# A Mamba block beside a top-2 expert layer on eight cores: z products per arriving token tile, and TensorE transposes in place of transposing transfers

## The chip, the cores and the metric

The kernel runs on the 8 cores of one Trainium2 chip. Each core takes one of eight sequences (2048 tokens of 1024 values); the cores share no data. The time is the device time of the slowest core in microseconds. A change is judged by that time against the kernel before.

## The reference, cut to what matters

```
xn = layernorm(x)                                # 2048 x 1024 on a core
z, xBC, dt = split(xn @ in_proj)                 # 2048 + 2304 + 32 columns
xBC = silu(causal_conv4(xBC)); x_part, B, C = split(xBC)
state = exp(A dt) state + (x_part dt) B;  y = state C     # scan over tokens, 32 heads of 64
g = (y + x_part D) * silu(z);  g = g * rsqrt(mean(g*g) + eps) * norm_w
moe = sum over the top 2 of 8 experts of w_e * (xn @ E_e)
out = x + g @ out_proj + moe
```

## The kernel before, in words

Every engine has a program of its own, written out in order, and waits on semaphores. The work falls into three stages.

**Stage 1, normalisation and projections.** The tokens come in 16 tiles of 128 (`XR`). DVE takes each tile's mean and variance (`stats`, L1225 to L1228), GpSimd (POOL) makes the reciprocal deviation and shift (`rstd_of`, `shift_of`), ACT normalises (`normalise`, L1063), and for tiles 8, 10, 12 and 14 GpSimd does it (L679). TensorE turns each normalised tile (`xn_transpose`, L773), ACT or DVE copies it out of PSUM into `XN`, and eight small products give dt and the gate (`dt_gate`, L786). 36 x units follow (`x_proj`, L805): 18 column blocks of 128 (B, C and 16 of x) by two halves of the tokens, 16 matmuls each. ACT copies a unit out twice (`x_out`, L1087 and L1090), DVE applies three taps of the convolution (`x_conv`, L1238), ACT applies silu and SP stores x rows, feature by token, to `sxd`. 64 z products (`z_proj`, L826) of 8 matmuls each, 16 token tiles by 4 blocks of 512 columns, stand between the units as `z_after` says: none before unit 2, then one after each unit, two after each from unit 8 on, two more at the end. `z_proj(u)` waits until the z product two before has been read out by ACT, behind the silu of an earlier unit. At units 7 to 18 DVE also does the routing of the experts: `dt_first`, `top_two`, `dt_second`, `positions`, four `one_hot` groups (L1367 to L1392) and `ids_out`. TensorE's `slot_ids(g)` (L871), after units 15 to 18, needs `one_hot(g)`, which DVE does after the convolution of unit 13+g.

**Stage 2, experts.** 39 slots of 128 gathered tokens: an indirect DMA fetches the rows (`XST`), TensorE turns them (L914), ACT copies, 16 matmuls multiply by the expert's weights (L934), DVE scales (`YST`, L1454), SP stores.

**Stage 3, scan.** 16 chunks of 128 tokens. TensorE forms new states (`p_half`, L969, L974) and outputs (`y_half`, L993, L999), turns the gated result (`y_transpose`, L1012) and multiplies by the output weights (`out_proj`, L1031, 32 matmuls). The chunk's x rows, token by feature, come in `SX` by a transposing DMA from `sxd` (`chunk_x`, L542); B, token by feature (`BTM`), by one transposing DMA (L577). DVE multiplies them by the decays (`decay_x`) and by D (`skip_x`), updates the state (L1482), scales, gates and sums.

DMAs are issued by SP (queue 1) and by GpSimd (queue 0; all that change f32 to bf16 are here: weights `WT`, `WZ`, `WE`). The room of the expert weights `WE` first holds `XR`, `XNT` and eight `WT` tiles; GpSimd issues two rows of `WE` after each x unit from unit 4 on.

The wait which later parts speak of, in `z_proj` before:

```
                if u >= 8:
                    e.wait_ge(z_ev, u - 1)
```

Of the kernel before, what the change touches and what calls it, by code (L numbers as in the profile page):

```python
# [27 lines left out]
G_AFTER = [4, 7, 10, 13]  # L28
NXU = 36
NZU = 64  # L30

# [51 lines left out]
def transpose_uses():  # L83
    r = Ring()
    for c in range(8):
        r.add(("xn", c))
    for n in range(NXU):
        if n < 8:
            r.add(("xn", 8 + n))
        if n == 11:  # L90
            r.add(("seg", 0))
            r.add(("seg", 1))
        if n == 12:
            r.add(("rank", 0))
        if n == 15:
            r.add(("ids", 0))
    for s in range(NSLOT):
        r.add(("slot", s))
        if s in G_AFTER:
            r.add(("g", G_AFTER.index(s)))  # L100
    return r


def build_nc():
# [23 lines left out]
    with ExitStack() as top:  # L128
# [9 lines left out]
        wt_ld = [sem("wt_ld%d" % i) for i in range(8)]  # L138
# [7 lines left out]
        xn_pool = sem("xn_pool")  # L146
        xn_tr = sem("xn_tr")
        xn_ev = sem("xn_ev")
        xn_evd = sem("xn_evd")
# [9 lines left out]
        btm_ld = sem("btm_ld")  # L159
        z_mm = sem("z_mm")  # L160
        z_ev = sem("z_ev")
        z_st = [sem("z_st%d" % i) for i in range(4)]
# [30 lines left out]
        sx_ld = [sem("sx_ld%d" % i) for i in range(3)]  # L193
# [100 lines left out]
        WT = [at("WT%d" % i, NK * 128, BF16, room(i, 4)) for i in range(8)]  # L294
# [58 lines left out]
        YST = [at("YST%d" % i, D, BF16, p + i * 4096) for i in range(2)]  # L353
# [23 lines left out]
        SX = rooms("SX", 3, DI, BF16, SXO)  # L377
        SZ = rooms("SZ", 3, DI, BF16)
        DTX = rooms("DTX", 2, DI, BF16, [WZO, XSTO])
        XD = rooms("XD", 2, DI, BF16, [WZO + 4096])  # L380
# [66 lines left out]
        def wt_of(ft):  # L447

            return ft % 8, ft // 8 + 1

        def z_bank(u):

            return u % 2 if u >= 6 else 0
# [10 lines left out]
        def prog_sync(e):  # L464
# [18 lines left out]
            def all_stored():  # L483
                for i in range(4):
                    e.wait_ge(sx_st[i], 16 * 8)
                for i in range(4):
                    e.wait_ge(z_st[i], 16 * 16)

            def store_tokens(c):
                if c < 8:  # L490
                    e.wait_ge(xn_act, c + 1)
                elif c % 2:
                    e.wait_ge(xn_act, 8 + (c - 7) // 2)
                else:
                    e.wait_ge(xn_pool, (c - 6) // 2)
# [6 lines left out]
            for c in range(1, 8):  # L502
# [4 lines left out]
            for c in range(8, NCH):  # L507
                tokens(c)
            for c in range(10):
                store_tokens(c)  # L510
            for n in range(NXU + 1):
                if n < 6:
                    store_tokens(10 + n)
# [22 lines left out]
            def chunk_x(c):  # L536
                b = c % 3
                if c == 2:
                    e.wait_ge(e_mm, NSLOT)
                if c >= 3:  # L540
                    e.wait_ge(xd, c - 2)
# [34 lines left out]
            all_stored()  # L576
            e.dma_start_transpose(out=v3(BTM[:], NCH), in_=BFM[:]  # L577
                                  ).then_inc(btm_ld, 16)
            for s in range(NSLOT):
                if s < 16:  # L580
                    out_weights(s)
                if s == 24:
                    chunk_x(0)
                    chunk_x(1)
                slot_out(s)
            chunk_z(0)
            chunk_x(2)
# [1068 lines left out]
```

## Time and profile before

| what | us |
|---|---|
| median of 3 runs | 653.54 |
| lowest, highest | 650.47, 655.76 |
| profiled execution, slowest core (4), span | 650.7 |
| spans of the eight cores | 643.1 to 650.7 |

The profiled execution has its span as its only listed time; the span stands 2.84 us under the median of the timed runs. On a row of the profile PE is TensorE's matmuls, PEld its weight loads, DVE is VectorE, ACT ScalarE, POOL GpSimd, SPq the queue of SyncE. A row of the timeline has start, duration, engine, line, operation, destination<-source, and in brackets the idle time before it with what ended it. Matmuls overlap, so the time of one is read from start to start.

### The profile page before, as it was taken

Reading aid. Unit: us, or ns where it says so; the run is one execution under the profiler, and the core shown is the slowest. Engines: PE = TensorE matmul, PEld = TensorE weight load, DVE = VectorE, ACT = ScalarE, POOL = GpSimd, SP = SyncE. Lnnn points to the kernel's source line nnn. Section 1 sums busy time; section 2 is a strip of 40 time slices with the busy share of each in tenths; the row PEclk is TensorE's granted clock in tenths of the full one; section 3 lists DMA queues with packets and bytes.
Section 4 is the critical chain, followed back from the end, with each engine's and each line's share of the span. In section 5 each row is a group of like instructions: output and inputs, shape, how many; then the busy total and the mean of one; then the engine's idle time right before and its main releaser. Section 6 shows DMA issues by size and latency. Waiting matters only on the chain.

```text
span 650.7 us, 11239 instructions; the slowest of 8 cores (643.1 to 650.7 us)
## 1 busy us (share of the span) xinstructions
PE 600.2 (92%) x3374; PEld 293.9 (45%) x3374; DVE 419.3 (64%) x454; ACT 336.4 (52%) x420; POOL 192.7 (30%) x244
## 2 busy tenths in 40 slices
PE   1856989999999999997999999999699999999997
PEld 0523534445444444443555555554244444444443
DVE  4449777599965645643333333335789898998984
ACT  3745769665466566564455522221454445454452
POOL 3569613111122210032222222220424334243330
PEclk9978989999999999999999999999799999999999
DMA  8998599999999998457998747552899999999973
GB/s 234 248 232 255 114 181 178 189 185 192 182 214 169 172 181 194 129 133 165 265 301 249 251 141 156 172 127 100 228 184 193 252 219 232 209 238 264 190 211 123
DMA packets 88488, 127.74 MB, mean 196 GB/s; under 512 B 41776, under 2 KB 50224, under 8 KB 87920
## 3 DMA queue, kind: packets, MB, share of 16 engines
q1 hardware_dynamic: 69200, 82.63, 46.9%
q0 software_dynamic: 19232, 44.39, 40.9%
q8 instruction: 32, 0.52, 0.3%
q14 instruction: 24, 0.20, 0.1%
HBM read 104.27 MB, written 39.58 MB: 221 GB/s over the span
## 4 chain that ended last, share of the span: by engine, by line
PE 68%; DVE 12%; DMA 6%; DVEq 5%; issue 4%; ACT 3%; SPq 1%; another core or an unknown queue 0%; ACTq 0%; POOLq 0%
PE PA L934 20%; PE PZ L1031 13%; PE PA L805 12%; PE PZ L826 12%; DVE ACC L1238 6%; DMA XR<-x 5%; PE PT L914 3%; PE PA L999 2%; PE PA L974 2%; PE PA L969 2%; PE PA L993 2%; PE PT L1012 1%; DVE S L1482 1%; DVEq L1519 1%; ACT ACC L1090 1%
## 5 line engine op out<-in xcount | busy, mean ns | idle before, releaser
L1238 DVE SCALAR_TENSOR_TENSOR ACC<-XB,CF,ACC 128x1024 f32<-128x1024 bf16 x108 | 139.2, 1290 | 66.7 <-ACT ACC L1090 61.2
L934 PE MATMUL PA<-WE,XTT 128*128 x624 | 141.1, 379 | 1.8 <-ACT XTT L1176 1.6
L805 PE MATMUL PA<-XN,WT 128*128 128x512 bf16 x576 | 135.0, 388 | 1.1 <-ACT XN L1069 0.6
L826 PE MATMUL PZ<-WZ,XN 128*128 128x512 bf16 x512 | 119.4, 386 | 0.4 <-ACT ZST L1107 0.3
L1454 DVE TENSOR_SCALAR YST<-PA,WSL 128x1024 bf16<-128x1024 f32 x39 | 50.1, 1284 | 104.1 <-PE PA L934 91.2
L1031 PE MATMUL PZ<-WOUT,GTT 128*128 128x512 bf16 x512 | 113.1, 379 | 1.0 <-ACT GTT L1199 0.9
L934 PEld LDWEIGHTS PA<-WE,XTT 128*128 128x128 bf16 x624 | 59.6, 98 | 66.8 <-issue 2.6
L805 PEld LDWEIGHTS PA<-XN,WT 128*128 128x128 bf16 x576 | 57.0, 100 | 70.7 <-issue 7.8
L1176 ACT COPY XTT<-PT 128x1024 bf16<-128x1024 bf16 x39 | 39.5, 1012 | 84.0 <-PE PT L914 84.0
L826 PEld LDWEIGHTS PZ<-WZ,XN 128*128 128x128 bf16 x512 | 50.1, 99 | 61.4 <-issue 4.1
L1031 PEld LDWEIGHTS PZ<-WOUT,GTT 128*128 128x128 bf16 x512 | 50.0, 98 | 61.6 <-issue 1.9
L653 POOL DMA_INDIRECT XST<-xnd,IDX x39 | 38.1, 978 | 125.2 <-PE PT L914 91.8
L1192 ACT CAST YB<-PA 128x1024 bf16<-128x1024 f32 x32 | 32.4, 1012 | 53.9 <-PE PA L999 53.9
L623 POOL DMA_DIRECT2D WE<-we x64 | 34.3, 542 | 84.8 <-PE PA L805 84.1
L1204 ACT ACTIVATE SQJ<-GG 128x2048 bf16<-128x2048 bf16 x16 | 30.6, 1912 | 42.4 <-DVE GG L1503 42.4
L1090 ACT ACTIVATE ACC<-PA,CF 128x1024 f32<-128x1024 f32 x36 | 43.8, 1215 | 0.0
L1100 ACT ACTIVATE SXF<-ACC 128x1024 bf16<-128x1024 f32 x32 | 34.0, 1061 | 13.5 <-DVE ACC L1238 13.3
L1482 DVE TENSOR_TENSOR S<-PA,WST 128x1024 bf16<-128x1024 f32 x30 | 36.6, 1220 | 4.7 <-PE PA L974 3.6
L1087 ACT CAST XB<-PA 128x1024 bf16<-128x1024 f32 x36 | 36.4, 1012 | 0.0
L1107 ACT ACTIVATE ZST<-PZ 128x512 bf16<-128x512 f32 x64 | 35.3, 599 | 0.5 <-DMA szd<-ZST 0.5
L1199 ACT COPY GTT<-PT 128x1024 bf16<-128x1024 bf16 x32 | 32.5, 1018 | 1.2 <-PE PT L1012 1.2
L773 PE MATMUL PT<-CB,XNT 128*128 128x128 bf16 x128 | 12.3, 253 | 21.8 <-ACT XNT L1063 13.6
(145 smaller groups left out, 614.2 us busy)
## 6 DMA issues: line engine op xcount, KB each, us to landing
WE<-we POOLq DMA_DIRECT2D x64, 256.0 KB, 9.4
ysd<-YST SPq DMA_DIRECT2D x39, 256.0 KB
XR<-x SPq DMA_DIRECT2D x16, 512.0 KB, 17.7
szd<-ZST SPq DMA_DIRECT2D x64, 128.0 KB, 8.4
sxd<-SXF SPq DMA_DIRECT2D x32, 256.0 KB, 7.1
WOS<-wo SPq DMA_DIRECT2D x16, 512.0 KB
SZ<-szd SPq DMA_DIRECT2D x16, 512.0 KB
XC<-x SPq DMA_DIRECT2D x16, 512.0 KB, 9.1
```

The lines of the kernel that those rows point to most:

```text
L653: e.indirect_dma_start(out=XST[s % 3][:], out_offset=None, in_=xnd, in_offset=bass.IndirectOffsetOnAxis(ap=IDX[:, s:s + 1], axis=0)).then_ ...
L805: li = e.matmul(PA[:, (n % 2) * 1024 + j * 512: (n % 2) * 1024 + (j + 1) * 512], WT[b][:, k * 128:(k + 1) * 128], XN[:, k * L + half * D + ...
L826: li = e.matmul(PZ[:, b * 512:(b + 1) * 512], XN[:, k * L + c * 128:k * L + (c + 1) * 128], WZ[blk % 2][:, k * 512:(k + 1) * 512], start=( ...
L934: li = e.matmul(PA[:, (s % 2) * 1024 + j * 512: (s % 2) * 1024 + (j + 1) * 512], XTT[s % 2][:, k * 128:(k + 1) * 128], WE[k][:, bass.ds(fi ...
L1031: li = e.matmul(PZ[:, j * 512:(j + 1) * 512], GTT[c % 2][:, k * 128:(k + 1) * 128], WOUT[:, k * D + j * 512: k * D + (j + 1) * 512], start ...
L1087: e.copy(XB[b][:, 4:1028], ps).then_inc(xb_ev, 1)
L1090: e.activation(ACC[b][:], ps, AF.Identity, scale=CF[:, C_CW + ft * 4:C_CW + ft * 4 + 1], bias=CF[:, C_CB + ft:C_CB + ft + 1]).then_inc(acc ...
L1107: e.activation(ZST[u % 4][:], PZ[:, z_bank(u) * 512:(z_bank(u) + 1) * 512], AF.Silu).then_inc(z_ev, 1)
L1176: e.copy(XTT[s % 2][:], tpb(("slot", s), True)).then_inc(st_ev, 1)
L1238: li = e.scalar_tensor_tensor(ACC[b][:], XB[b][:, 4 - t:1028 - t], CF[:, C_CW + ft * 4 + t:C_CW + ft * 4 + t + 1], ACC[b][:], ALU.mult, AL ...
L1454: e.tensor_scalar(YST[s % 2][:], PA[:, (s % 2) * 1024:(s % 2 + 1) * 1024], WSL[:, s:s + 1], None, ALU.mult).then_inc(e_ev, 1)
L1482: e.tensor_tensor(v3(S[(c + 1) % 2][:, sl], 32), v3(PA[:, 0:1024], 32), mid(WST[:, c * NH:(c + 1) * NH], 32, NH), ALU.mult).then_inc(s_new, 1)
```

## The change

Stage 1 opens with the z products of block 0: `dt_gate(c)`, `z_proj(c)` and the transpose of tile c+2, so that 16 z products stand before the first x unit. The x units follow in the order of column block, both halves at a time, with 42 z products spread over the 36 units, and 6 at the end. ACT normalises all 16 tiles, DVE copies all 16 transposed tiles. GpSimd issues the first z weights ahead of everything, stores the first 16 z results itself, and `WT` has 4 buffers instead of 8. The expert rows start after the last tile is normalised, two per x unit. In stage 2 TensorE turns B (two groups of 8 transposes, after slots 17 and 20) and the x rows of chunks 0 and 1 (four groups, `XT_AFTER`); in stage 3 the x rows of chunk c+3 are turned in the middle of `out_proj(c)`, and ACT copies them to `SX`. x rows are loaded untransposed for two chunks at a time (`XF`).

```diff
+BT_AFTER = [17, 20]
+XT_AFTER = [25, 27, 29, 31]
+NZL = 6
+NWT = 4
 def unit(n):
-    if n < 16:
-        return n % 8, n // 8
-    return 8 + (n - 16) // 2, (n - 16) % 2
+    return n // 2, n % 2
 def z_after(n):
-    return 6 + 2 * (n - 7) if n >= 8 else max(n - 1, 0)
+    return NCH + (NZU - NZL - NCH) * (n + 1) // NXU
...
 # SyncE
-            def chunk_x(c):
...
-                e.dma_start_transpose(
-                    out=v3(SX[b][:], 1), in_=sxd[:, c * 128:(c + 1) * 128]
-                ).then_inc(sx_ld[b], 16)
+            def pair_x(p):
...
+                e.dma_start(
+                    out=v3(XF[b][:], 16),
+                    in_=sxd.rearrange("(a q) t -> q a t", q=128)[
+                        :, :, p * 256:(p + 1) * 256]
+                ).then_inc(xf_ld[b], 16)
-            all_stored()
-            e.dma_start_transpose(out=v3(BTM[:], NCH), in_=BFM[:]
-                                  ).then_inc(btm_ld, 16)
...
 # GpSimd
+            def store_z(u):
+                e.wait_ge(z_ev, u + 1)
+                e.dma_start(out=szd[u, :, 0:512], in_=ZST[u % 4][:]
+                            ).then_inc(z0_st[u % 4], 16)
+            e.dma_start(out=WDG[:], in_=d["wdg"]).then_inc(wdg_ld, 16)
+            z_weights(0)
+            for c in range(NCH):
+                if c >= 5:
+                    store_z(c - 5)
                 rstd_of(c)
                 shift_of(c)
...
+                if c == 8:
+                    proj_weights(0)
+                if c == 12:
+                    z_weights(1)
+                if c == 14:
+                    proj_weights(1)
...
-                e.tensor_scalar(XNT[c][:], XR[c][:], MV[:, 2 * c:2 * c + 1],
-                                RSTD[:, c:c + 1], ALU.subtract, ALU.mult
-                                ).then_inc(xn_pool, 1)
...
 # TensorE
-            for c in range(8):
+            for c in range(4):
                 xn_transpose(c)
                 if c >= 1:
                     dt_gate(c - 1)
-                if c == 4 or c == 5:
-                    x_proj(c - 4, [0])
+            for c in range(NCH):
+                if c >= 3:
+                    dt_gate(c)
+                z_proj(c)
+                if c == 2:
+                    xn_transpose(4)
+                if 3 <= c < NCH - 2:
+                    xn_transpose(c + 2)
...
+            def x_transpose(c, h):
+                b, nth = xf_of(c // 2)
+                e.wait_ge(xf_ld[b], 16 * nth)
...
+                for j in range(8):
+                    o_ = (h * 8 + j) * 256 + c % 2 * 128
+                    li = e.transpose(dst[:, j * 128:(j + 1) * 128],
+                                     XF[b][:, o_:o_ + 128], ident)
+                li.then_inc(x_tr, 1)
...
+                    if k == 8 and j == 0 and c + 3 < NCH:
+                        x_transpose(c + 3, 0)
+                        x_transpose(c + 3, 1)
...
 # ScalarE
-            for c in range(8):
-                if c < 7:
-                    normalise(c + 1)
-                xn_out(c)
+            for c in range(NCH):
+                normalise(c)
+                if c >= 3:
+                    z_out(c - 3)
+            dt_out(0)
+            for u in range(NCH - 3, NCH):
+                z_out(u)
+            dt_out(1)
...
+            def sx_out(c, h):
+                e.wait_ge(x_tr, 2 * c + h + 1)
...
+                e.copy(SX[c % 2][:, h * 1024:(h + 1) * 1024], src
+                       ).then_inc(sx_ev, 1)
...
 # VectorE
                 if s == 35:
                     decay_x(0)
-                    skip_x(0)
                 if s == 37:
                     decay_x(1)
+            skip_x(0)
```

TensorE's order at the start of the program, before (PT holds transposes, PZ and PA products; the number behind `XNT` or `WT` names a buffer):

```order
L773 MATMUL PT<-CB,XNT_109 128x128 x8
L786 MATMUL PZ<-WDG,XN 128x40 x8
L773 MATMUL PT<-CB,XNT_110 128x128 x8
L786 MATMUL PZ<-WDG,XN 128x40 x8
L805 MATMUL PA<-XN,WT_98 128x512 x8
L773 MATMUL PT<-CB,XNT_111 128x128 x8
```

and after the change:

```order
L775 MATMUL PT<-CB,XNT_105 128x128 x8
L786 MATMUL PA<-WDG,XN 128x40 x8
L818 MATMUL PZ<-WZ_160,XN 128x512 x24
L775 MATMUL PT<-CB,XNT_106 128x128 x8
L786 MATMUL PA<-WDG,XN 128x40 x8
L818 MATMUL PZ<-WZ_160,XN 128x512 x8
L775 MATMUL PT<-CB,XNT_107 128x128 x8
```

Half an x unit behind tile 4 gave way to three z products behind tile 3, and one z product then stands with each tile.

TensorE's order at units 13 to 16, where `slot_ids` (HOTV, HOTP) waits for DVE, before:

```order
L805 MATMUL PA<-XN,WT_103 128x512 x16
L826 MATMUL PZ<-WZ_165,XN 128x512 x16
L805 MATMUL PA<-XN,WT_104 128x512 x16
L826 MATMUL PZ<-WZ_165,XN 128x512 x16
L805 MATMUL PA<-XN,WT_105 128x512 x16
L826 MATMUL PZ<-WZ_165,XN 128x512 x16
L871 MATMUL PT<-HOTV_158,HOTP_156 128x200 x8
```

and after:

```order
L802 MATMUL PA<-XN,WT_100 128x512 x16
L818 MATMUL PZ<-WZ_161,XN 128x512 x8
L802 MATMUL PA<-XN,WT_101 128x512 x16
L818 MATMUL PZ<-WZ_160,XN 128x512 x8
L802 MATMUL PA<-XN,WT_101 128x512 x16
L818 MATMUL PZ<-WZ_160,XN 128x512 x8
L863 MATMUL PT<-HOTV_154,HOTP_152 128x200 x8
```

Each unit has 8 z matmuls behind it where it had 16.

TensorE's order in a chunk of the scan, before:

```order
L999 MATMUL PA<-DTX_185,GT 128x512 x2
L1031 MATMUL PZ<-WOUT,GTT_208 128x512 x32
L969 MATMUL PA<-S_200,CB 128x512 x2
```

and after:

```order
L1025 MATMUL PA<-DTX_183,GT 128x512 x2
L1059 MATMUL PZ<-WOUT,GTT_206 128x512 x16
L926 MATMUL PT<-CB,XF_174 128x128 x16
L1059 MATMUL PZ<-WOUT,GTT_206 128x512 x16
L995 MATMUL PA<-S_198,CB 128x512 x2
```

16 transposes of x rows now divide the output product.

## Rows read from the trace of the kernel before

**Rows 1.** The page: busy time, share of the span, instructions

```profile
PE 600.2 (92%) x3374; PEld 293.9 (45%) x3374; DVE 419.3 (64%) x454; ACT 336.4 (52%) x420; POOL 192.7 (30%) x244
```

**Rows 2.** Timeline of PE, the start

```profile
9.96 1.01 PE L773 MATMUL PT<-CB,XNT 128*128 128x128 bf16 x8 [9.96 <-ACT XNT L1063]
...
22.14 3.57 PE L805 MATMUL PA<-XN,WT 128*128 128x512 bf16 x8 [0.45 <-DMA WT<-wx]
...
51.22 0.61 PE L773 MATMUL PT<-CB,XNT 128*128 128x128 bf16 x8 [2.13 <-POOL XNT L679]
51.67 0.36 PE L786 MATMUL PZ<-WDG,XN 128*128 128x40 bf16 x8
51.87 1.89 PE L826 MATMUL PZ<-WZ,XN 128*128 128x512 bf16 x8
```

**Rows 3.** Timeline of DVE, the start: statistics of tiles 0, 1, 8 and 11

```profile
5.18 0.69 DVE L1225 BATCH_NORM_STATS2 BST<-XR 128x6 f32<-128x512 f32 x1 [5.18 <-DMA XR<-x]
...
9.08 0.70 DVE L1225 BATCH_NORM_STATS2 BST<-XR 128x6 f32<-128x512 f32 x1 [2.33 <-DMA XR<-x]
...
28.08 0.69 DVE L1225 BATCH_NORM_STATS2 BST<-XR 128x6 f32<-128x512 f32 x1 [4.66 <-DMA XR<-x]
...
42.57 0.69 DVE L1225 BATCH_NORM_STATS2 BST<-XR 128x6 f32<-128x512 f32 x1 [3.08 <-DMA XR<-x]
```

**Rows 4.** Loads of z weights: landing times of all four, the first slowest

```profile
DMA to landing us min/median/max: 11.3/12.1/16.0
```

**Rows 5.** The chain in order of time, PE from unit 8 on

```profile
93.70 3.64 PE PA L805 x16
97.35 3.45 PE PZ L826 x16
100.80 3.45 PE PA L805 x16
```

**Rows 6.** Timeline of DVE, routing between the convolutions

```profile
93.06 0.17 DVE L1269 TENSOR_SCALAR ANEG<-ANEG 128x32 f32<-128x32 f32 x1
...
99.88 4.01 DVE L1238 SCALAR_TENSOR_TENSOR ACC<-XB,CF,ACC 128x1024 f32<-128x1024 bf16 x3
...
107.61 4.00 DVE L1238 SCALAR_TENSOR_TENSOR ACC<-XB,CF,ACC 128x1024 f32<-128x1024 bf16 x3
...
133.88 0.16 DVE L1325 COPY NCNT<-PT 128x8 f32<-128x8 f32 x1
...
138.68 4.00 DVE L1238 SCALAR_TENSOR_TENSOR ACC<-XB,CF,ACC 128x1024 f32<-128x1024 bf16 x3
...
147.51 4.00 DVE L1238 SCALAR_TENSOR_TENSOR ACC<-XB,CF,ACC 128x1024 f32<-128x1024 bf16 x3
```

**Rows 7.** Timeline of PE, slots 0, 1 and 2

```profile
300.12 3.70 PE L934 MATMUL PA<-WE,XTT 128*128 x16 [1.56 <-ACT XTT L1176]
306.14 0.61 PE L914 MATMUL PT<-CB,XST 128*128 128x128 bf16 x8 [2.31 <-DMA XST<-xnd,IDX]
...
311.05 1.24 PE L934 MATMUL PA<-WE,XTT 128*128 x5
```

**Rows 8.** Windows of stages 1 and 3: busy PE, PEld, DVE, ACT, POOL; clock, DMA share, GB/s

```profile
97.00:121.00 24.00, 24.00 (x113) 10.89 (x112) 16.84 (x28) 19.19 (x27) 6.91 (x13) 1.00 1.05 175
480.00:500.00 20.00, 20.00 (x106) 9.53 (x105) 18.06 (x18) 10.49 (x11) 5.99 (x5) 1.00 1.18 202
```

**Rows 9.** The chain in order of time, scan: output products of chunks 0 and 13, transposes

```profile
469.99 6.91 PE PZ L1031 x32
478.62 0.89 PE PT L1012 x16
...
621.02 6.91 PE PZ L1031 x32
```

**Rows 10.** Timeline of DVE, one chunk of the scan: state update to state update

```profile
489.32 1.22 DVE L1482 TENSOR_TENSOR S<-PA,WST 128x1024 bf16<-128x1024 f32 x1
...
501.39 1.22 DVE L1482 TENSOR_TENSOR S<-PA,WST 128x1024 bf16<-128x1024 f32 x1
```

More of the change, by code:

```diff
@@ L100, in transpose_uses @@
             r.add(("g", G_AFTER.index(s)))
+        if s in BT_AFTER:
+            r.add(("bt", BT_AFTER.index(s)))
+        if s in XT_AFTER:
+            r.add(("xt", XT_AFTER.index(s)))
     return r
@@ L137, in build_nc @@
         wdg_ld = sem("wdg_ld")
-        wt_ld = [sem("wt_ld%d" % i) for i in range(8)]
+        wt_ld = [sem("wt_ld%d" % i) for i in range(NWT)]
         wz_ld = [sem("wz_ld%d" % i) for i in range(2)]
@@ L158, in build_nc @@
         sx_st = [sem("sx_st%d" % i) for i in range(4)]
-        btm_ld = sem("btm_ld")
+        bt_tr = sem("bt_tr")
+        bt_ev = sem("bt_ev")
         z_mm = sem("z_mm")
         z_ev = sem("z_ev")
+        z0_st = [sem("z0_st%d" % i) for i in range(4)]
         z_st = [sem("z_st%d" % i) for i in range(4)]
@@ L192, in build_nc @@
         wo_cast = sem("wo_cast")
-        sx_ld = [sem("sx_ld%d" % i) for i in range(3)]
+        xf_ld = [sem("xf_ld%d" % i) for i in range(3)]
+        x_tr = sem("x_tr")
+        sx_ev = sem("sx_ev")
         sz_ld = [sem("sz_ld%d" % i) for i in range(3)]
@@ L293, in build_nc @@
               for i in range(NCH)]
-        WT = [at("WT%d" % i, NK * 128, BF16, room(i, 4)) for i in range(8)]
+        WT = [at("WT%d" % i, NK * 128, BF16, room(i, 4)) for i in range(NWT)]
         XNT = [at("XNT%d" % i, D, BF16, room(i % 8, 6 + i // 8))
@@ L352, in build_nc @@
         ACC = [at("ACC%d" % i, D, F32, p + i * 4096) for i in range(2)]
-        YST = [at("YST%d" % i, D, BF16, p + i * 4096) for i in range(2)]
+        YST = [at("YST%d" % i, D, BF16, p + i * 2048) for i in range(2)]
+        DTXO = p + 4096
         p += 8192
@@ L501, in prog_sync @@
                         ).then_inc(id_ld, 16)
-            for c in range(1, 8):
+            for c in range(1, NCH):
                 tokens(c)
@@ new lines, in prog_gpsimd @@
+                if c == 12:
+                    z_weights(1)
+                if c == 14:
+                    proj_weights(1)
+            for u in range(NCH - 5, NCH):
+                if u == NCH - 3:
+                    proj_weights(2)
+                    proj_weights(3)
+                store_z(u)
+            e.wait_ge(xn_act, NCH)
+            for n in range(NXU + 1):
+                if n >= 1:
+                    e.wait_ge(xh_mm, n)
+                if n % 2 == 0 and NWT <= n // 2 + 3 < 18:
+                    proj_weights(n // 2 + 3)
+                if n == 3:
@@ L795, in x_proj @@
                 e.wait_ge(wt_ld[b], 16 * nth)
+                if n == 1:
+                    e.wait_ge(dl_ev, 2)
                 if n >= 2:
                     e.wait_ge(acc0, n - 1)
-                if half == 0:
-                    e.wait_ge(xn_ev, 4 * (parts[-1] + 1))
-                else:
-                    e.wait_ge(xn_ev, 12)
-                    e.wait_ge(xn_evd, 4)
                 for k in range(NK):
-                    for j in parts:
+                    for j in range(2):
                         li = e.matmul(
@@ L875, in slot_ids @@
                 li.then_inc(ids_mm, 1)
-            for c in range(8):
+            for c in range(4):
                 xn_transpose(c)
@@ L1409, in ids_out @@
                                 ).then_inc(ids_ev, 1)
-            for c in range(12):
-                stats(c)
+            for c in range(NCH + 2):
+                if c < NCH:
+                    stats(c)
+                if c >= 2:
+                    xn_out(c - 2)
             e.wait_ge(cf_ld, 16)
@@ L1442, in products_out @@
                         e.wait_ge(sx_st[i], 16 * 8)
-                    for i in range(4):
-                        e.wait_ge(z_st[i], 16 * 16)
+                    for u in range(NZU - 4, NZU):
+                        z_stored(e, u)
                 e.tensor_tensor(v3(GT[:, q4 * 512:(q4 + 1) * 512], 4),
```

263 lines of the change are left out of this document (119 added, 144 removed).

## The prediction

> **What bounds the kernel now.** Read the page's busy times first: PE has matmuls in flight for 92% of the span, DVE 64%, ACT 52%, GpSimd 30% [rows 1]. So an edit counts where it adds work to PE or lets PE wait. Then the timeline of the start: PE's first transpose comes at 9.96, and until the last tiles are in it works in pieces, here with a wait of 2.13 for a tile that GpSimd normalised [rows 2]. DVE's statistics show the pace of the tiles: 3.9 us between the first two, and 14.5 us for three tiles between 28.08 and 42.57, while the weights of x and z come in beside them [rows 3]. From 93.70 on PE works without a gap worth naming: 3.45 us for 16 matmuls of 512 columns [rows 5]. Twenty-eight x units and 58 z products are left there. In units: 28 x 3.45 + 58 x 1.727 = 196.8; the segment sums, ranks, four `slot_ids` and two slot transposes are some 7.1 by their starts (they stand in both kernels and cancel). The sum ends at 297.6, and slot 0 starts at 300.12 [rows 7], so stage 1 is bound by PE's own work from unit 8 on, plus 2 us. Everything that DVE does for the routing is hidden there, since a unit with its two z products gives it 6.9 us. Slot 2, the first in steady state, starts at 311.05 after a wait of 2.31 for a gather [rows 7]. In the scan PE and DVE run nearly level: thirteen chunks from 469.99 to 621.02 are 11.62 us each [rows 9].
>
> The sum below is made against the span of 650.7, which is 2.84 under the median of the runs; the difference found is put on the median.
>
> **Part 1, the start.** Four pieces on PE per token tile are wanted: a transpose (51.22 to 51.67: 0.45), the dt and gate product (0.20) and a z product of 8 matmuls (half of 3.45: 1.73) [rows 2, 5]. When does the first z product start? It needs the first z weights, 2 MB in f32, and tile 3. The weights are now issued at about 2 us. In the kernel before the slowest such load took 16.0 us, with others in flight, and the quickest 11.3 [rows 4], so they land between 13 and 18. While they come, tiles come slower than alone: at 4.8 us a tile as between 28.08 and 42.57 at worst, tile 3 would be there at 19.6; at the 3.9 of the first two, at 16.9 [rows 3]. I take 17 to 18, since the load is off by then. From tile 0's statistics to its transpose it takes 4.8 (5.18 to 9.96) [rows 2, 3], then a transpose and a dt product: z 0 starts at about 23. PE's work from there is 16 z (27.6), 12 transposes (5.4), 13 dt products (2.6), and 1.7 for a first z at the low clock (8 matmuls took 3.57 at 22.14 and 1.89 at 51.87 [rows 2]): 37.3. Tiles do not bound this: once the z weights are in, the remaining 12 tiles have 2.35 us each, against the 4.8 with five casting loads around and at most 3.9 alone, and the window from 10 us on will carry little but them; that is a choice between the rows, and 4.8 is the bad end. DVE's share is two statistics of 0.69 [rows 3], their summary and a copy of about as much, and so about level with PE; ACT's a normalisation and a silu. I add 1.2 for the z stores: they stand in GpSimd's queue behind the second z weights, and `z_out(12)` needs the store of z 8. The first x unit then starts at T0 = 61.5, bounds 58 and 72.
>
> In one sentence by itself: the Trainium skill (DMA: Bandwidth & Descriptors, Queues, rings and completion order) says that each DMA engine takes turns between the queue rows that have work, packet by packet. With equal turns the z weights would halve the tiles' rate and tile 3 would be there at about 16, and T0 at 60.5; the rows say less than half for the tiles (4.8 against at most 3.9, with DVE's own pace hiding the quick end), and they go into the sum.
>
> **Part 2, the units.** At T0 PE has left 36 x (124.3), 48 z (82.9) and the same 7.1: 214.3. Before, 203.9 was left at 93.70. Now the waits. A unit carries 1.17 z products: 5.47 us where it was 6.9. DVE needs 4.0 for a convolution. Its extras are `dt_first` and `top_two` 6.8 (93.06 to 99.88), `dt_second` 3.7 (103.9 to 107.61), `positions` 4.8 (133.88 to 138.68), and a unit with `one_hot` takes 8.83 (138.68 to 147.51) [rows 6]. Put unit 7 at 0. PE alone has unit 15's z done at 52.8. DVE starts convolution 7 at 5.75 and is never idle but for the segment sums: 9.8, 16.6, conv 8 at 20.7, 24.4, conv 11 at 36.5, conv 12 at 42.4, positions 47.2, then the four groups at 56.0, 64.9, 73.7 and 82.5. `slot_ids(0)` waits to 56.0 (+3.2), and the three behind it run in step with DVE, 8.83 for PE's 6.2, so that PE leaves unit 18 at 83.3 where its own work is 71.8: a stall of 11.5 us which was hidden before. After that DVE has 1.4 us per unit to spare. At the end the six z products cover the last convolution, silu, store and gather: `z_proj(60)` waits 2.0 for ACT behind silu 35, and the waits of 1.56 and 2.31 [rows 7] go, since slot 1's successor is ready 4 us ahead. T(1) ends at T0 + 214.3 + 11.5 + 2.0 = T0 + 227.8; slot 0, a transpose, slot 1, a transpose (7.8) and 0.5 of start-up bring slot 2 to T0 + 236.1 = 297.6. Before: 311.05. **Gain 13.4.**
>
> The DMA load: an x unit now has two expert rows (1 MB of f32), half an x weight tile, a store of 256 KB and z stores of 150 KB, 1.87 MB in 5.47 us, 342 GB/s counted at the source. The window 97 to 121 moved 175 GB/s counted at the destination with a share of 1.05, thus full [rows 8]; with three fifths of that casts, 280 at the source. So a backlog of 0.25 MB per unit builds up. An x weight tile is issued six units (33 us) ahead of its use, and the 11.5 us of stall lets the queue catch up; I price it at nothing. Uncovered it would cost about one us per unit behind unit 20, 10 us.
>
> **Part 3, the slots.** Two groups of B and four of x rows, 8 transposes each, 0.45: **+2.7** on a full PE. ACT and DVE copy in their idle time. The transposing DMA of B goes; PE did not wait for it.
>
> **Part 4, the scan.** `skip_x(0)` moves behind the last slot on DVE, which the last slot's output and the first product cover but for 0.3. Sixteen transposes took 0.89 [rows 9], and each of thirteen chunks gets that: full price 11.6. What is hidden? PE's work in a chunk is 8 + 8 matmuls (3.45), 0.89 and 6.91 = 11.25, to 12.14 now. DVE's circle, when PE is in time, was 12.07 (489.32 to 501.39) [rows 10], and the mean of PE and DVE together 11.62 [rows 9]. The 0.37 that PE waited per chunk is taken up; I take 12.2 per chunk, 13 x 0.58 = **+7.5**, bounds 0 (DVE sets the pace alone) and 11.6. What the transposing loads took from the DMA engines (share 1.18 in 480 to 500 [rows 8]) was waited for by nobody on the path, so their going gives 0. The Trainium skill (Advanced Engine Details and Errata, X-Bar Transpose (TRN2)) says that transposing DMAs are as fast as plain ones; that speaks against the change as my row does, with nothing won by their going; a price above plain would only matter if something waited.
>
> **Sum.** -13.4 + 2.7 + 0.3 + 7.5 = -2.9: 650.7 goes to 647.8, the median of 653.54 to 650.6; I say 651.
>
> **Rivals.** *The start runs late (slower).* Store of z 8 stands behind 2 MB of z weights issued at about 45.5. If that load takes the 16.0 of [rows 4], it lands at 61.5, an x weight tile behind it later, and the stores of z 10 and 11 after that; z 16 and the dt results, on which unit 1 waits, come at 70 to 72. T0 is in effect 71, 9.5 later: 660.5. It decides from a landing of about 57 on. For: the queue is in order and xnd stores load it. Against: the quick end, 11.3, lands at 56.8. *The routing stall is smaller and the scan's transposes lie under DVE (faster).* If DVE sets the scan's pace, 4 of the 7.5 go, and with T0 at 58, 3.5 more: 643.5. For: in the scan PE waited 0.37 per chunk. Against: 12.14 is above all that DVE needs. *The x weights come late.* 10 us at the full price above: 661. For: demand above what the window moved. Against: 33 us of lead.
>
> **Numbers.** My forecast 0.47, the late start 0.17, the hidden scan 0.28, the late weights 0.08. A measurement of this kernel tells about 1% from no change, 6.5 us: faster is below 647. The forecast's own spread, 645 to 657, gives 0.1 to faster and 0.03 to slower; faster 0.33, within 0.44, slower 0.23. The range 638 to 664 holds the cases but for some 2 in 10.
>
> **What would show it.** Right: the first x unit at 58 to 65; PE waiting at `slot_ids` for DVE, four times, 3 us each; unit 7 to 18 in 83 us; slot 2 at 294 to 301; scan chunks of 12.1 to 12.4 with PE's idle time nearly gone. Wrong: tiles reaching DVE later than every 2.4 us behind tile 4, ACT waiting for z stores near 55, units waiting for x weights, chunks of 11.6 or 12.5.

## The result, and the profile after

| | before | after |
|---|---|---|
| median of the timed runs on one chip, us | 654.54 | 669.03 (668.28 to 684.15, 4 runs) |
| slowest core's span in the profile, us | 650.7 | 666.7 |
| mean span of the eight cores, us | 646.7 | 664.9 |

The 684.15 is from a run in which two cores had a lower granted clock and longer spans; the ratios here leave such runs out.

The change makes the kernel slower: ratio 1.0233, 95% interval [1.019, 1.0276]. That it is slower is clear; whether by more or less than 2% is not. The prediction of 651.0 (638 to 664) missed.

The page after, busy time of each engine, answers to [rows 1]: PE is busy 13.5 us longer, and its share stays at 92% only because the span grew.

```profile
PE 613.7 (92%) x3646; PEld 308.4 (46%) x3646; DVE 428.4 (64%) x468; ACT 359.5 (54%) x444; POOL 169.4 (25%) x260
```

The timeline of PE, the start (against [rows 2]). z 0 starts at 25.45, two of the later products wait for ACT to read out the one two before (`ZST`), and the first x unit starts at 70.95:

```profile
25.45 4.90 PE L818 MATMUL PZ<-WZ,XN 128*128 128x512 bf16 x14
...
47.34 1.89 PE L818 MATMUL PZ<-WZ,XN 128*128 128x512 bf16 x8
...
50.92 1.89 PE L818 MATMUL PZ<-WZ,XN 128*128 128x512 bf16 x8 [1.05 <-ACT ZST L1131]
...
64.92 3.57 PE L818 MATMUL PZ<-WZ,XN 128*128 128x512 bf16 x8 [3.93 <-ACT ZST L1131]
...
68.59 2.53 PE L818 MATMUL PZ<-WZ,XN 128*128 128x512 bf16 x8
70.95 3.62 PE L802 MATMUL PA<-XN,WT 128*128 128x512 bf16 x16
```

ACT's timeline says who holds the z buffers: ACT itself waited for the store of the product four before, twice, first for z 4's and then for z 8's.

```profile
50.18 0.60 ACT L1131 ACTIVATE ZST<-PZ 128x512 bf16<-128x512 f32 x1 [1.76 <-DMA szd<-ZST]
...
64.17 0.60 ACT L1131 ACTIVATE ZST<-PZ 128x512 bf16<-128x512 f32 x1 [4.25 <-DMA szd<-ZST]
```

And the DMA view of 50.5 to 52 gives the landing time of the store of z 8, issued at 51.33 behind the second z weights (49.71, landed after 13.7). The store before it (z 7, issued before those weights) took 6.9:

```profile
szd<-ZST POOLq DMA_DIRECT2D x1, 128.0 KB, 12.8
```

The windows around that wait (busy PE, PEld, DVE, ACT, POOL; clock, DMA share, GB/s). Behind the second wait the granted clock is 0.51, which is the lower level of 1.2 GHz: two z products take 3.57 and 2.53 us where one took 1.89.

```profile
55.00:60.00 5.00, 4.93 (x49) 2.78 (x48) 2.02 (x4) 3.16 (x4) 3.31 (x8) 1.00 1.04 149
60.00:65.00 5.00, 0.89 (x17) 0.84 (x18) 0.78 (x2) 0.83 (x3) 0.00 (x0) 0.81 0.90 259
65.00:70.00 5.00, 5.00 (x20) 1.95 (x20) 0.00 (x0) 1.25 (x4) 2.17 (x4) 0.51 0.73 160
```

The routing, PE's timeline. Four waits for DVE at `slot_ids`, in step, as forecast, and one for a z buffer earlier (ACT was late behind DVE's routing). Behind the first two waits shown here the work runs at the lower clock (0.53 in 138 to 141, 0.50 in 169 to 172): a z product takes 3.56 for 1.89, an x unit 5.22 for 3.62.

```profile
138.16 3.56 PE L818 MATMUL PZ<-WZ,XN 128*128 128x512 bf16 x8 [3.16 <-ACT ZST L1131]
...
168.31 0.97 PE L863 MATMUL PT<-HOTV,HOTP 128*128 128x200 bf16 x8 [2.43 <-DVE HOTV L1429]
169.07 5.22 PE L802 MATMUL PA<-XN,WT 128*128 128x512 bf16 x16
...
177.16 0.85 PE L863 MATMUL PT<-HOTV,HOTP 128*128 128x200 bf16 x8 [1.15 <-DVE HOTV L1429]
...
185.99 0.85 PE L863 MATMUL PT<-HOTV,HOTP 128*128 128x200 bf16 x8 [1.08 <-DVE HOTV L1429]
...
194.82 0.85 PE L863 MATMUL PT<-HOTV,HOTP 128*128 128x200 bf16 x8 [1.34 <-DVE HOTV L1429]
```

Slots 0 to 2, PE's timeline (against [rows 7]). The two waits of before are gone, but slot 2 starts at 309.87, only 1.2 us ahead:

```profile
302.07 3.62 PE L955 MATMUL PA<-WE,XTT 128*128 x16
305.53 0.61 PE L935 MATMUL PT<-CB,XST 128*128 128x128 bf16 x8
...
309.87 2.32 PE L955 MATMUL PA<-WE,XTT 128*128 x10
```

The last slots, PE's timeline. This is new: a wait for a gather, one put down to ACT behind it, and 9.04 us for 32 matmuls that take 7.07 at the full clock.

```profile
452.31 1.01 PE L935 MATMUL PT<-CB,XST 128*128 128x128 bf16 x8 [2.62 <-DMA XST<-xnd,IDX]
455.00 9.04 PE L955 MATMUL PA<-WE,XTT 128*128 x32 [1.68 <-ACT XTT L1196]
```

DVE's timeline of the same place: DVE scales a slot's product into `YST`, which has two buffers, and here it waited for the store that empties one. TensorE may start a slot's product only when DVE has done the one two before, so a late store can hold PE as a late gather does.

```profile
452.82 1.28 DVE L1494 TENSOR_SCALAR YST<-PA,WSL 128x1024 bf16<-128x1024 f32 x1 [9.49 <-DMA ysd<-YST]
```

The DMA issues of 425 to 450: the gathers (`XST`), the second x pair (`XF`) and the slots' stores (`ysd`) all land late. The gather issued at 411.0 took 3.9, those issued at 427.5, 431.4, 435.3 and 439.2 took 8.2, 9.7, 9.2 and 12.9. The pair was issued at 436.0, when the first of these four had landed (435.7), so it can't be the reason for that one.

```profile
ysd<-YST SPq DMA_DIRECT2D x5, 256.0 KB, 9.3
XF<-sxd SPq DMA_DIRECT2D x1, 1024.0 KB, 15.9
XST<-xnd,IDX POOLq DMA_INDIRECT x4, 9.4
```

The scan, the chain in order of time (against [rows 9]): thirteen chunks from 479.47 to 637.50, 12.16 each.

```profile
479.47 3.53 PE PZ L1059 x16
483.01 0.89 PE PT L926 x16
483.90 3.45 PE PZ L1059 x16
...
637.50 6.91 PE PZ L1059 x32
```

For the experiments I read four marks in PE's timeline of each core and take the mean of eight: A, the first x unit; B, the transpose of slot 2; C, the first output product of the scan; D, the last one. They separate the stages, and a mean of eight does not rest on one core's gather. The kernel before has its first x unit among the tiles, so it has no A.

| kernel | A | A to B | B to C | C to D | mean span |
|---|---|---|---|---|---|
| before | - | (B at 302.5) | 164.7 | 169.1 | 646.7 |
| after | 70.6 | 234.4 | 172.3 | 177.1 | 664.9 |
| `e_ring` | 63.9 | 234.2 | 173.8 | 177.1 | 659.4 |
| `e_late` | 63.8 | 241.6 | 172.1 | 177.6 | 665.6 |
| `e_spread` | 71.2 | 231.1 | 173.0 | 177.0 | 662.7 |
| `e_pair27` | 71.9 | 234.9 | 171.8 | 177.0 | 666.0 |
| `e_pad` | 71.1 | 234.5 | 166.4 | 177.2 | 659.6 |
| `e_onet` | 70.8 | 234.8 | 172.7 | 166.9 | 655.6 |
| `e_oldscan` | 71.3 | 234.5 | 165.5 | 168.9 | 651.0 |
| `f_all` | 63.4 | 230.3 | 167.4 | 176.9 | 648.4 |
| `g_all` | 63.0 | 230.4 | 166.3 | 177.1 | 647.2 |
| `f_old` | 63.3 | 230.2 | 166.0 | 169.1 | 639.3 |
| `g_old` | 63.1 | 230.1 | 163.8 | 168.7 | 636.4 |

After against before: B is 2.5 later, B to C costs 7.6 more, C to D 8.0 more. All ratios below are to the kernel before.

### The profile page after: what moved, and what is told of

The parts are those of the page before. It is cut to its first block, busy times and chain, and to the rows that moved or that the text cites. A ratio compares the mean times of both kernels' runs of the same rounds, so it can differ in the third digit from the quotient of the medians.

```text
span 666.7 us, 11902 instructions; the slowest of 8 cores (662.5 to 666.7 us)
## 1 busy us (share of the span) xinstructions
PE 613.7 (92%) x3646; PEld 308.4 (46%) x3646; DVE 428.4 (64%) x468; ACT 359.5 (54%) x444; POOL 169.4 (25%) x260
## 4 chain that ended last, share of the span: by engine, by line
PE 75%; DMA 9%; DVE 8%; issue 3%; DVEq 2%; ACT 2%; POOL 1%; SPq 0%; ACTq 0%; POOLq 0%
PE PA L955 19%; PE PZ L1059 17%; PE PA L802 13%; PE PZ L818 11%; DVE ACC L1275 4%; DMA szd<-ZST 3%; PE PT L935 3%; DMA XR<-x 2%; PE PT L926 2%; PE PA L1019 2%; PE PA L1025 2%; DMA XST<-xnd,IDX 2%; PE PA L995 2%; PE PA L1000 2%; PE PT L1037 2%
## 5 line engine op out<-in xcount | busy, mean ns | idle before, releaser
L955 PE MATMUL PA<-WE,XTT 128*128 x624 | 142.9, 383 | 1.7 <-ACT XTT L1196 1.7
L818 PE MATMUL PZ<-WZ,XN 128*128 128x512 bf16 x512 | 124.8, 392 | 11.2 <-ACT ZST L1131 11.1
L802 PE MATMUL PA<-XN,WT 128*128 128x512 bf16 x576 | 131.8, 382 | 0.0
L1059 PE MATMUL PZ<-WOUT,GTT 128*128 128x512 bf16 x512 | 115.4, 379 | 0.9 <-ACT GTT L1233 0.9
L1131 ACT ACTIVATE ZST<-PZ 128x512 bf16<-128x512 f32 x64 | 37.3, 594 | 21.2 <-PE PZ L818 15.1
L1207 ACT COPY SX<-PT 128x1024 bf16<-128x1024 bf16 x32 | 31.0, 1016 | 25.8 <-PE PT L926 25.8
L1519 DVE TENSOR_TENSOR S<-PA,WST 128x1024 bf16<-128x1024 f32 x30 | 36.6, 1221 | 10.2 <-PE PA L1000 10.2
L1093 ACT ACTIVATE XNT<-XR,NB,RSTD 128x1024 bf16<-128x1024 f32 x16 | 19.8, 1239 | 24.5 <-POOL NB L654 24.5
```

The costliest lines, as they stand in the source:

```text
L802: li = e.matmul(PA[:, (n % 2) * 1024 + j * 512: (n % 2) * 1024 + (j + 1) * 512], WT[b][:, k * 128:(k + 1) * 128], XN[:, k * L + half * D + ...
L818: li = e.matmul(PZ[:, b * 512:(b + 1) * 512], XN[:, k * L + c * 128:k * L + (c + 1) * 128], WZ[blk % 2][:, k * 512:(k + 1) * 512], start=( ...
L955: li = e.matmul(PA[:, (s % 2) * 1024 + j * 512: (s % 2) * 1024 + (j + 1) * 512], XTT[s % 2][:, k * 128:(k + 1) * 128], WE[k][:, bass.ds(fi ...
L1059: li = e.matmul(PZ[:, j * 512:(j + 1) * 512], GTT[c % 2][:, k * 128:(k + 1) * 128], WOUT[:, k * D + j * 512: k * D + (j + 1) * 512], start ...
L1131: e.activation(ZST[u % 4][:], PZ[:, u % 2 * 512:(u % 2 + 1) * 512], AF.Silu).then_inc(z_ev, 1)
L1519: e.tensor_tensor(v3(S[(c + 1) % 2][:, sl], 32), v3(PA[:, 0:1024], 32), mid(WST[:, c * NH:(c + 1) * NH], 32, NH), ALU.mult).then_inc(s_new, 1)
```

## The experiments

### `e_ring`: the start's stores get eight more buffers

```diff
+        ZX = [at("ZX%d" % i, 512, BF16, room(4 + i // 2, 4) + i % 2 * 1024)
+              for i in range(8)]
...
-                if u >= 4:
-                    z_stored(e, u - 4)
+                if 12 <= u < NCH:
+                    e.wait_ge(z0_st[u % 12], 16)
+                elif u >= NCH:
+                    z_stored(e, u - 4)
```

> The changed kernel with 12 buffers for the first 16 z results instead of 4, so that no z result waits for a store that stands in GpSimd's queue behind the second block of z weights. Theory 1 (the store of z 8 and z 9 behind those 2 MB of weights held the start): the waits of 1.1 and 3.9 us near 50 and 64 us and the low clock behind the second go, the first x unit starts at 62 to 64 instead of 70.95, and the time falls by 6 to 9 us, to about 661. Rival (the token tiles set the start, the waits for ACT only show it): first x unit at 69 or later, the time within 2 us of 669.

Ratio 1.0112 [1.0046, 1.0178]. PE's waits at 50.92 and 64.92 are gone and its last products before the first x unit run at 1.89 each. A falls by 6.7 us and nothing else moves but B to C, which grows by 1.5 (the late slots wait more there). The z 8 store took even longer, 16.2 us, in this profile, and nobody waited for it. So the store's delay cost time only through the ring of four. On the mean of eight the stores' waits and what came with them cost those 6.7 us.

### `e_late`: the same ring, the weights behind the stores

```diff
-                if c == 12:
-                    z_weights(1)
...
                 if u == NCH - 3:
+                    z_weights(1)
                     proj_weights(2)
```

> The changed kernel, still with 4 z buffers, in which GpSimd issues the second block of z weights (1 MB read, after tile 12 in the change) only behind the store of z 12. Theory L (the store of z 8 took 12.8 us because the z weights stand ahead of it in GpSimd's queue): that store falls to 5 to 7 us like the one before it, the wait of 3.93 us at 64.92 and the slow-clock product behind it go, T0 falls from 71 to about 66; the z weights land some 8 us later, so z 16 after the first x unit may wait up to 4 us; ratio 1.015 to 1.019. Rival (the DMA engines are full with tile loads and row stores, and the order on GpSimd's queue decides nothing): T0 stays at 70 to 72 and the ratio at 1.023 or above.

Ratio 1.0283 [1.0235, 1.033]. The load that was moved reads 2 MB of f32; the 1 MB of the expectation is what it writes. The store of z 8 landed in 3.9 us, and A came at 63.8: the weights ahead of it were what slowed it. The shorter wait stays (0.96 at 50.43), since z 4's store stands behind the first x weights, not behind these. But z 16 then waited for those weights, and the gain of A was given back whole in A to B (+7.2), so the ratio of 1.015 to 1.019 that I expected was missed. PE's timeline:

```profile
63.93 3.62 PE L801 MATMUL PA<-XN,WT 128*128 128x512 bf16 x16
72.04 3.38 PE L817 MATMUL PZ<-WZ,XN 128*128 128x512 bf16 x8 [4.50 <-DMA WZ<-wz]
75.21 3.86 PE L801 MATMUL PA<-XN,WT 128*128 128x512 bf16 x16
```

I had the wait (up to 4) and missed the low clock behind it: from unit 0 to unit 1 it takes 11.3 us, where 5.2 is normal (70.95 to 76.13 after), so 6.1 are lost for a wait of 4.50. The theory's mechanism stands, its gain doesn't.

### `e_spread`: the one-hot groups two units apart

```diff
-                if 13 <= n < 17:
-                    one_hot(n - 13)
-                if n == 18:
+                if n in (13, 15, 17, 19):
+                    one_hot((n - 13) // 2)
+                if n == 21:
                     ids_out()
```

with `slot_ids` after units 15, 17, 19 and 21, and GpSimd's wait for the ids at unit 20 in place of 22.

> The changed kernel with the four routing groups of DVE after units 13, 15, 17 and 19 instead of 13 to 16, TensorE's products of them after units 15, 17, 19 and 21. Theory 1 (units with one z product are too short to hide a routing group, 8.8 us of DVE against 6.2 of TensorE): a unit with and one without a group are 12.9 us of DVE against 11.6 of TensorE, the waits behind units 15 to 18 shrink from 7 to 10 us in all to 3 to 5, the time falls by 4 to 7 us, to about 664. Rival (the lag comes from the routing at units 7 to 12, before these groups): the waits move and the time stays within 2 us of 669.

Ratio 1.019 [1.012, 1.0259], no clear step from 1.0233 by the timed runs; by the marks A to B falls by 3.3 us, short of the 4 to 7 expected. On the slowest core two of the four waits for `slot_ids` are left, 2.44 and 1.52, and the one for a z buffer (3.15).

### `e_pair27`: x transposes and the second x pair earlier

```diff
-XT_AFTER = [25, 27, 29, 31]
+XT_AFTER = [23, 24, 25, 26]
...
-                if s == 33:
+                if s == 27:
                     pair_x(1)
```

> The changed kernel with the four groups of x transposes after slots 23 to 26 and the second pair of x rows loaded at slot 27 instead of 33. Theory 1 (the 1 MB load beside the gathers of the last slots held TensorE at slots 36 and 37): the gap of 5.4 us before slot 37 and the low clock behind it go, slots 2 to 38 take 147 us instead of 154, the time falls by 5 to 7 us, to about 662. Rival A (the load holds gathers wherever it stands): the same gap some six slots earlier, time within 2 us of 669. Rival B (the last gathers are slow by themselves): the gap stays at slot 37.

Ratio 1.0223 [1.0152, 1.0295], nothing won where 5 to 7 us were expected. The stall at slots 36 and 37 is gone, but I had moved the transposes too close behind the first pair's load, and PE waited for it (PE's timeline), with the low clock behind the wait. The run doesn't tell what the pair load does to the late slots by itself.

```profile
397.69 1.01 PE L926 MATMUL PT<-CB,XF 128*128 128x128 bf16 x8 [5.95 <-DMA XF<-sxd]
398.49 4.72 PE L955 MATMUL PA<-WE,XTT 128*128 x16
```

### `e_oldscan`: the new stage 1 with the old stages 2 and 3

The transposing transfers come back and all the transposes of B and x leave TensorE:

```diff
-BT_AFTER = [17, 20]
-XT_AFTER = [25, 27, 29, 31]
+BT_AFTER = []
+XT_AFTER = []
...
-            def pair_x(p):
+            def chunk_x(c):
...
+            e.dma_start_transpose(out=v3(BTM[:], NCH), in_=BFM[:]
+                                  ).then_inc(btm_ld, 16)
```

> The first stage of the changed kernel with the expert and scan stages of the kernel before: B and the x rows come by transposing transfers, TensorE turns neither. Theory 1 (TensorE's added transposes cost their full or nearly full time in the scan, 7 us, and 2.7 us in the slots, and the untransposed loads 7 us at slot 37): the time falls by 14 to 17 us, to 653 to 655, level with the kernel before. Rival (most of the loss lies in the first stage): 660 or more.

Ratio 1.0036 [1.0002, 1.0071]. B to C and C to D are those of before within 0.8. So 2.0% of the 2.3% belong to the transposes and loads of stages 2 and 3, and the new stage 1 alone gains nothing.

### `e_onet`: two of sixteen x transposes in a chunk

```diff
-                for j in range(8):
+                for j in range(8 if c < 3 else 1):
```

> The changed kernel with one of eight x transposes per group from chunk 3 on (14 of 16 left out per chunk; the x rows of those chunks are not all turned, so that part of the computation is left out). Copies by ScalarE, loads and order stay. Theory 1 (the 0.54 us per chunk by which the scan is slower, 12.16 against 11.62, is TensorE's own time for 16 transposes): the 12 chunks that turn fewer rows take 11.4 to 11.7 each, and the kernel is some 6 us faster than the changed one, ratio 1.014. Theory 2 (it is the copy of the turned rows on ScalarE, or VectorE's chain, that sets the chunk): 12.0 to 12.2 per chunk stay and the ratio stays at 1.023.

The kernel leaves most x rows of chunks 3 to 15 unturned, and with them that part of the result. Ratio 1.0104 [1.0055, 1.0152]. A chunk takes 11.36 in the chain (481.39 to 492.75), C to D falls by 10.2 us, 0.78 for each of thirteen chunks with 14 fewer transposes of 0.056. ScalarE's copies and the loads were all there, so the scan pays for PE's own time, whole. The timed ratio falls by 1.3%, some 8 us. It goes below the old kernel's 11.62, in which PE also waited a little (argued from [rows 9, 10], not tried).

### `e_pad`: the last nine gathers from a list of different rows

```diff
-                        ap=IDX[:, s:s + 1], axis=0)
+                        ap=IDX[:, min(s, 29):min(s, 29) + 1], axis=0)
```

> The changed kernel in which the gathers of slots 30 to 38 all use the row list of slot 29 (the tokens of those slots are left out of the result). Slots are filled up with one repeated row, and the last gathers take 9 to 13 us beside 3.5 to 4 for the earlier ones. Theory P (repeated rows make a gather slow): with a list of distinct rows the gathers from 430 us on take 4 to 6 us, the waits for a gather near slots 36 and 37 (2.62 and 1.68 us) and the slow clock behind them go, and the kernel is 4 to 7 us faster than the changed one, ratio 1.013 to 1.017. Theory Q (the 1 MB x pair load in 512-byte pieces issued at slot 33 slows them): the gathers stay at 9 to 13 us and the ratio at 1.023.

The kernel leaves the tokens of slots 30 to 38 out of the result. Ratio 1.0153 [1.0091, 1.0215]; B to C falls by 5.9 us. In the change an empty place of a slot has the product of the one-hot groups, zero, as its row number, so that a slot which is mostly empty gathers one row again and again. Here the number, size and place of the gathers are the same, and the rows differ: the DMA view of 425 to 450 has them at less than half the time, the stores beside them at a quarter and the pair at two thirds.

```profile
ysd<-YST SPq DMA_DIRECT2D x6, 256.0 KB, 2.4
XF<-sxd SPq DMA_DIRECT2D x1, 1024.0 KB, 9.9
XST<-xnd,IDX POOLq DMA_INDIRECT x5, 4.2
```

The two gathers beside the pair load took 6.1 and 7.4; so the pair slows them somewhat as well, but TensorE didn't wait for a gather, and for `YST` only 0.87.

### `f_all` and `f_old`: the repairs together

`f_all` is the changed kernel with the ring, the spread groups and this:

```diff
-XT_AFTER = [25, 27, 29, 31]
+XT_AFTER = [25, 26, 27, 28]
...
-                if s == 33:
+                if s == 29:
                     pair_x(1)
```

> The changed kernel with three repairs together: 12 z buffers for the first 16 z products, the one-hot groups spread over units 13, 15, 17, 19 (their products one unit later each), and the x transposes of chunks 0 and 1 after slots 25 to 28 with the second x pair loaded at slot 29 in place of slot 33. Theory A (the losses are independent: ring 1.2%, spread 0.4%, and the stall near slot 37, about 6 us or 0.9%, goes with the earlier pair load): ratio to the kernel before 0.998, some 655 us. Theory B (the stall near slot 37 is in the late gathers themselves, and an earlier pair load only moves it, as after slot 23 in the run with the pair at slot 27): the same stretch from slot 2 to slot 38 stays near 154 us and the ratio is 1.007. Both expect T0 (first x unit) near 64.5 and slot 0 near 292.

Ratio 0.9977 [0.9957, 0.9997], as theory A has it. B to C is 167.4; with the ring alone it was 173.8, with the spread groups alone 173.0, so the fall belongs to the new places of the pair load and the x transposes. The two gathers behind the pair's issue (407.75) still took 10.9 and 10.6, and PE waited 2.09 for `YST`. Why this meeting costs less four slots earlier no run shows.

`f_old` is `e_oldscan` with the ring and the spread groups.

> The changed stage 1 with the 12 z buffers and the spread one-hot groups, and stages 2 and 3 of the kernel before (transposing transfers, no transposes of B or x on TensorE). If stage 1's gain is passed on whole: the run with the old stages 2 and 3 had ratio 1.0036; less 8 us for the ring and 4 us for the spread gives 0.985, 647 us, with slot 0 near 291. If the later stages don't follow (the last slots or the scan wait for transfers that do not come earlier): the gain ends by slot 37 and the ratio stays above 0.995.

Ratio 0.9871 [0.982, 0.9921], 644.76 us against 652.91 of before: 1.3% faster than the kernel before, and so than the changed one. Stage 1's gain goes through to the end (A to B 230.2, B to C and C to D as before).

### `g_all` and `g_old`: different rows in the empty places

```diff
+                e.tensor_scalar(CMP[:, 0:40], WSL[:], 0.0, None,
+                                ALU.is_equal)
...
+                e.tensor_scalar(CMP[:, 0:40], CMP[:, 0:40],
+                                CF[:, C_IOTP:C_IOTP + 1], None, ALU.mult)
...
+                e.tensor_tensor(IDF[:], IDF[:], CMP[:, 0:40], ALU.add)
```

> The run with the three repairs together (ratio 0.9977), and the empty places of the experts' slots filled with 128 different row numbers in place of one repeated number (where the weight is zero; five small operations on VectorE in ids_out). The result is the same. Theory P (a gather of one repeated row is slow, and costs PE the waits of 0.69 and 2.09 us near 422 to 427 and the slow clock behind them): gathers after 420 us take 4 to 6 us in place of 7.8, those waits go, ratio 0.990 to 0.994. Rival (only the pair load of x rows, issued at slot 29, makes them slow): the gathers during it stay at 8 to 11 us, and the ratio at 0.996 to 0.999.

Ratio 0.9983 [0.9965, 1.0001]. A miss in time: the gathers behaved as theory P says (7.5 and 5.5 beside the pair load, then 3.3, 4.0, 4.7), PE's waits for them went, and the ratio is the rival's. I had priced it from `f_all`'s slowest core; on the mean, B to C had only 1.1 us to give.

> The changed stage 1 with both repairs and stages 2 and 3 of the kernel before (ratio 0.9871), and different row numbers in the empty places of the slots. There no x pair load exists, yet the last three gathers took 7.0, 9.6 and 8.6 us, with no wait of TensorE on them. Theory P: these gathers fall to about 4 us (so the repeated row alone makes them slow), and since TensorE did not wait for them the time stays: ratio 0.984 to 0.989. Rival (late stores or output weights slow them): they stay at 7 to 10 us.

Ratio 0.9878 [0.9829, 0.9926], and here the pair load does not exist. The gathers from 420 us on, landing times on the slowest core, in `f_old` (three):

```profile
DMA to landing us min/median/max: 7.0/8.6/9.6
```

and in `g_old`, where nothing differs but the numbers in the list and the small operations that make them (one landing recorded):

```profile
DMA to landing us min/median/max: 3.8/3.8/3.8
```

Cores 0 to 3, whose landings the traces have, agree: from 418 us on 6.1 to 10.4 us in `f_old`, 3.6 to 3.9 in `g_old`. The mean span is 2.9 us shorter, 2.2 of it in B to C; the timed ratios don't show that difference.

## Why the prediction was wrong, by its own steps

The sum of the prediction was -2.9, the spans differ by +16.0. On the slowest cores, term by term:

| term | forecast | measured | off by |
|---|---|---|---|
| T0, first x unit | 61.5 | 70.95 | +9.5 |
| T0 to slot 2 | 236.1 | 238.9 | +2.8 |
| slot 2 to chunk 0 of the scan, against before | +2.7 and +0.3 | +10.7 | +7.7 |
| thirteen chunks, against before | +7.5 | +7.0 | -0.5 |
| the tail | 0 | -0.5 | -0.5 |

The middle row: 309.87 to 479.47 is 169.6, and 311.05 to 469.99 was 158.9. The last: 29.2 behind chunk 13's product, 29.7 before.

**Part 1, the start: the step that failed is "I add 1.2 for the z stores".** The store of z 8 took 12.8 us and held z 12 by 3.93 us. The rival *the start runs late* had the place and T0 to the microsecond (71), and too small a chance. It gave the cause as the weights ahead of the store in the queue. `e_late` shows that, `e_ring` shows that the four buffers turn it into a wait. What neither forecast nor rival had is that a wait of about 4 us costs more than itself: the next products ran at the lower clock. Nor was z 0 late in the rival, so that it met 70.95 to the microsecond is in part luck.

From z 0 to T0 it took 45.5 us for the 37.3 of PE's work: 5.0 of waits for `ZST` (1.05 and 3.93), 2.3 at the lower clock and some 0.9 in small gaps. The first of the waits belongs to z 4's store, which stood behind the first x weights and landed after 9.6; the prediction did not have it. The rest of the step: z 0 came at 25.45 for "about 23", since tile 3 came at the bad end, 19.60 of the 19.6 that I had worked out for it and set aside; a tile with its z product then took 2.37 (PE's timeline, z products at 53.30 and 55.67), as summed, and the tiles did not bound it.

DVE's timeline shows tiles 1, 2, 3 and 4. Beside the load of z weights (issued at 2.70, landed after 16.0) 8.95 us passed between two tiles, behind it 2.24, where DVE no longer waited for a tile and set the pace itself:

```profile
7.97 0.69 DVE L1262 BATCH_NORM_STATS2 BST<-XR 128x6 f32<-128x512 f32 x1 [0.81 <-DMA XR<-x]
...
16.92 0.70 DVE L1262 BATCH_NORM_STATS2 BST<-XR 128x6 f32<-128x512 f32 x1 [7.38 <-DMA XR<-x]
...
19.60 0.70 DVE L1262 BATCH_NORM_STATS2 BST<-XR 128x6 f32<-128x512 f32 x1 [0.53 <-DMA XR<-x]
...
21.84 0.69 DVE L1262 BATCH_NORM_STATS2 BST<-XR 128x6 f32<-128x512 f32 x1
```

The Trainium skill (DMA: Bandwidth & Descriptors, Queues, rings and completion order) has the engines take turns between queue rows packet by packet; read as equal shares of the bytes, as the prediction read it, the load halves the tiles' rate, which from 2.24 is an estimate of 4.5 us for a tile at most, and has tile 3 at about 16. The measurements, 8.95 and 19.60, decide: equal turns were not equal shares here.

**Part 2, the units: right in mechanism and in the waits, 3 us short by the clock.** Units 7 to 18 took 86.6 (108.94 to 195.50) for 83.3. From start to start, the waits in them come to 11.4 us, where 11.5 was forecast; the missing 3.3 are the two stretches at the lower clock, behind the waits of 3.16 at 138.16 and 2.43 at 168.31. The four waits at `slot_ids` came as 2.43, 1.15, 1.08 and 1.34 for "3 us each"; a part of the stall fell on two z products instead (3.16 at 138.16 and 1.30 at 191.60), whose buffer ACT reads out late while DVE is at the routing. `e_spread` gets 3.3 of it back. The x weights never kept a unit waiting, as priced. The end of the stage went as forecast: a wait of 1.66 for `z_proj(60)`, where 2.0 was summed, and none at the slots. That gain was smaller than it looked, since [rows 7] are those of one core: the mean of eight has B at 302.5 before, where that core has 306.14. The waits for gathers that I booked as a gain were largely that core's own.

**Part 3, the slots: the second step that failed is "+2.7 on a full PE", which left out the loads.** The six groups of transposes are priced there; the other 5 us (on the mean, 7.6 in all) to 8 us (on the slowest cores, 10.7) came from the last slots. Their lists hold one repeated row number in the empty places, which makes the gathers slow (`e_pad`; `g_old` against `f_old`), in the old stages as well. What the change adds is the 1 MB pair load at slot 33 into just these gathers. Late gathers are only one half of it: the slots' stores land late too and hold DVE at the two `YST` buffers, and PE's last long wait in this place is for `YST` in `e_ring` (2.58), `e_late` (2.02), `e_spread` (2.77) and `e_onet` (2.80). It is there in `e_oldscan` too (2.06), which has no pair load, and is 0.87 in `e_pad`. More `YST` buffers were not tried. `e_pad` takes away the one cause and `f_all` moves the other, and either alone ends nearly all of the stall (B to C 166.4 and 167.4, from 172.3; before 164.7). That an x pair is one DMA of 1 MB among the gathers, and what it does to the stores and slots beside it, the prediction didn't ask.

**Part 4, the scan: right.** 12.16 per chunk for 12.2; `e_onet` and `e_oldscan` show that it is PE's own time for the transposes. With the transposing transfers back, in `e_oldscan`, C to D is that of before, so they held nobody up there, as priced. It is the term that was known to be a loss, and that remains: `f_all` and `f_old` differ by C to D, 7.8 us, and by little else.

**The rivals.** *Late start* happened; alone it was to give 660.5, and the last slots (7.7) and the units (2.8), less 1.0 in the scan and the tail, make up most of the way to 669.03. *Hidden scan* fell with `e_onet`. *Late x weights* never showed.

## What to carry to other kernels

A store that frees a buffer has to be priced at its landing time behind the largest load ahead of it on its queue, and the ring of buffers has to cover that time: four tiles of 2.4 us didn't cover 12.8 here, twelve did. The two `YST` buffers of the last slots are the same case. When TensorE takes over a transfer's work, add its time in full wherever it was busy, and ask which new load (here 1 MB in 512-byte pieces) falls among transfers with no slack. Read a gain that rests on one or two waits from all cores, not from the slowest one.

## What was not expected of the hardware

- A gather of 128 rows in which one row repeats is slow: 7.0 to 9.6 us against 3.8 with different rows, at the same place in the same program (`f_old`, `g_old`). With a 1 MB load beside it, 12.9 against 7.4 (after, `e_pad`), and the stores beside these gathers took 9.3 against 2.4 us. Why repeated rows are slow was not settled.
- Waits of PE of 2.4 to 6 us were mostly followed by matmuls at the lower level of the clock, so that they cost more than they last: 3.93 at 64.92 (2.3 us more: 3.57 and 2.53 for twice 1.89), 3.16 at 138.16 (1.7 more), 2.43 at 168.31 (1.6 more), 4.50 in `e_late` (1.6 more), 5.95 in `e_pair27` (1.1 more by the 4.72 for 3.62). Not always: the same wait of 3.15 in `f_all` (130.80) and `g_old` (131.02) had 1.89 behind it, the full clock. What decides between the two was not settled.
